# First attention: order of the scores, the router's steps and the second scaling in each engine's list

## What was changed

It reorders steps in the lists; no instruction is added or dropped. On TensorE the second half of the scores (s1) goes ahead of pt2, and the router's three matmul steps go from before v0, y and k3 to before v2, y and pt0. On ScalarE the router's copies go from before v0 and y to before v2 and k0. On VectorE the router's normalisation (part 1) goes from the end of a pass to before max2 of the next one; its top-8 chain (part 2) goes from before ynorm to before scale2; and scale2 and scale3 change places with ystats, yaggr and ynorm as shown.

```diff
--- before.py
+++ after.py
@@ -481,13 +481,13 @@
         ring = m.psum("a_ring", [P, 3, BANK])
         route = Route(nc, m, g, m.psum("r_bank", [P, BANK]))
 
-        PE = Steps(m.sem("a_pe"), ["m", "s0", "pt2", "s1", "pt3", "pv0", "pv1", "v0", "v1", "v2", "x", "v3", "y",
+        PE = Steps(m.sem("a_pe"), ["m", "s0", "s1", "pt2", "pt3", "pv0", "pv1", "v0", "v1", "v2", "x", "v3", "y",
                                    "k0", "k1", "k2", "k3", "q0", "q1", "pt0", "pt1"])
         SC = Steps(m.sem("a_act"), ["pt2", "pt3", "exp0", "pv0", "exp1", "pv1", "v0", "exp2", "v1", "exp3", "v2", "x",
                                     "v3", "y", "k0", "k1", "k2", "k3", "q0", "q1", "pt0", "pt1"])
         VE = Steps(m.sem("a_dve"), ["max0", "max1", "sub0", "sub1", "max2", "max3", "sub2", "sub3", "norm",
                                     "sum0", "sum1", "recip0", "scale0", "scale1", "sum2", "sum3", "recip1",
-                                    "ystats", "go", "yaggr", "scale2", "ynorm", "scale3"])
+                                    "scale2", "ystats", "go", "yaggr", "scale3", "ynorm"])
         PO = Steps(m.sem("a_pool"), ["y1", "y2", "g1", "g2", "x1"])
         RING = [n for n in PE.names if n[0] not in "ms"]
         RSLOTS = 3
@@ -603,8 +603,8 @@
 
                     emit = {"m": masks, "s": score, "v": proj_v, "y": out, "x": t_in, "k": proj_k, "q": proj_q}
                     for n in PE.names:
-                        if n in ("v0", "y", "k3") and routes(it - 2):
-                            route.on_tensor(pe, it - 2, ("v0", "y", "k3").index(n))
+                        if n in ("v2", "y", "pt0") and routes(it - 2):
+                            route.on_tensor(pe, it - 2, ("v2", "y", "pt0").index(n))
                         if n in RING:
                             i = RING.index(n) - RSLOTS
                             pe.wait_ge(SC.sem, SC.at(RING[i], it if i >= 0 else it - 1))
@@ -621,8 +621,8 @@
             def _(act):
                 def body(it):
                     for n in SC.names:
-                        if n in ("v0", "y") and routes(it - 2):
-                            route.on_scalar(act, it - 2, ("v0", "y").index(n))
+                        if n in ("v2", "k0") and routes(it - 2):
+                            route.on_scalar(act, it - 2, ("v2", "k0").index(n))
                         if not runs(n, it):
                             SC.skip(act, n, it)
                             continue
@@ -670,8 +670,8 @@
             def _(dve):
                 def body(it):
                     for n in VE.names:
-                        if n == "ynorm" and routes(it - 2):
-                            route.on_vector(dve, it - 2, 2)
+                        if n in ("max2", "scale2") and routes(it - 2):
+                            route.on_vector(dve, it - 2, 1 + ("max2", "scale2").index(n))
                         if not runs(n, it) or (n == "go" and not runs("y", it)):
                             VE.skip(dve, n, it)
                         elif n == "norm":
@@ -725,7 +725,6 @@
                     if routes(it - 1):
                         dve.wait_ge(PO.sem, PO.at("x1", it))
                         route.on_vector(dve, it - 1, 0)
-                        route.on_vector(dve, it - 1, 1)
 
                 over_tiles(nc.vector, body)
 
```

## The program it belongs to

```python
# sublayer 1: perceiver attention, 16 heads of 64, the queries come from the normalised x
kv_input = concatenate((layernorm(ctx), ln), axis=1);  q = ln @ Wq;  k, v = split(kv_input @ Wkv)
sim  = where(mask, einsum(q * scale, k), -max);  attn = softmax(sim)
x = x + tanh(g_xattn[0]) * layernorm(einsum(attn, v) @ Wout)
# sublayer 2: 4 of 64 experts for each token
xf = layernorm(x);  sel = sigmoid(xf @ expert_sel.T);  sel_val, sel_idx = top_k(sel, 4)
out = sum over chosen experts of gate * (relu(xf @ keys[e]) @ values[e])
x = x + tanh(g_ffn[0]) * out
# sublayers 3 and 4: a second attention on ctx, and a mixture of 32 experts with a shared one
```

## The kernel as it stood

| what | value |
|---|---|
| median of 3 runs | 1779.08 us (1778.09 to 1786.1) |
| the profiled execution's own time | 1787.23 us |
| its span | 1785.5 us |
| busy TensorE / weight loads | 1530.1 us (86%) / 1206.1 us (68%) |
| busy VectorE / ScalarE / GpSimd | 1226.5 (69%) / 893.3 (50%) / 773.5 us (43%) |

### One profiled run, no edit

The page is one execution under the profiler, slowest core; times in us unless marked ns, Lnnn a source line. Parts: engine busy times, 40 slices in busy tenths (PEclk is TensorE's granted clock), DMA queues, the critical chain, the costliest instruction groups (busy, mean ns, idle before and its releaser), DMA issues. The chain is left out here.

```text
span 1785.5 us, 52535 instructions
## 1 busy us (share of the span) xinstructions
PE 1530.1 (86%) x16560; PEld 1206.1 (68%) x16561; DVE 1226.5 (69%) x3312; ACT 893.3 (50%) x2023; POOL 773.5 (43%) x1080
## 2 busy tenths in 40 slices
PE   0799998999999895289938898889888999999999
PEld 0577777777777773289936777777765766776676
DVE  4477877787778775267306777777666777777776
ACT  0466666666666662155515555555552433433433
POOL 5034333433443344422257777777623333333333
PEclk9999999999999997699969999999998999999999
DMA  9400000000000000656610000000000000000000
GB/s 246 119 8 14 16 12 12 15 15 12 12 16 13 12 12 20 194 160 191 186 46 20 24 19 22 23 18 24 18 8 2 6 4 4 6 4 4 6 4 7
DMA packets 75838, 69.28 MB, mean 39 GB/s; under 512 B 17506, under 2 KB 63954, under 8 KB 75666
## 3 DMA queue, kind: packets, MB, share of 16 engines
q1 hardware_dynamic: 57858, 32.34, 6.6%
q0 software_dynamic: 13824, 34.89, 6.1%
q10 hardware_dynamic: 4112, 1.48, 0.3%
HBM read 41.41 MB, written 27.26 MB: 38 GB/s over the span
## 5 line engine op out<-in xcount | busy, mean ns | idle before, releaser
L1597 ACT ACTIVATE d_th<-d_g_bank 128x512 f32<-128x512 f32 (+1 forms) x160 | 85.6, 535 | 239.5 <-PE d_u_bank L1536 107.8
L1746 POOL TENSOR_TENSOR d_h<-d_a,d_wts 128x512 f32<-128x512 f32 x128 | 134.5, 1051 | 101.1 <-DVE d_a L1638 47.4
L1410 POOL DMA_INDIRECT c_fetched<-expert_outputs,c_out_rows x128 | 134.1, 1048 | 60.9 <-issue 32.2
L445 POOL DMA_INDIRECT expert_tokens<-r_kept,r_rows x128 | 128.2, 1002 | 50.1 <-issue 33.5
L1564 PE MATMUL d_y_bank<-wT,d_hT 128*128 128x128 f32 x1088 | 148.4, 278 | 0.0
L1564 PEld LDWEIGHTS d_y_bank<-wT,d_hT 128*128 128x128 f32 x1088 | 133.9, 192 | 12.7 <-issue 9.0
L1628 DVE SCALAR_TENSOR_TENSOR d_a<-d_th,d_g_bank 128x512 f32<-128x512 f32 (+1 forms) x160 | 97.0, 606 | 56.2 <-ACT d_th L1597 27.1
L738 POOL TENSOR_TENSOR a_tmp<-a_mv,eps 128x1 f32<-128x1 f32 x32 | 15.5, 485 | 275.2 <-DVE a_mv L716 271.2
L1533 PE MATMUL d_g_bank<-wT,d_xfT 128*128 128x512 f32 x256 | 132.4, 599 | 1.8 <-ACTq L66 0.9
L1536 PE MATMUL d_u_bank<-wT,d_xfT 128*128 128x512 f32 x256 | 131.6, 596 | 0.0
L593 PE MATMUL a_ring<-a_kvT,wkv 128*128 128x256 f32 x512 | 126.7, 392 | 2.0 <-ACTq L66 1.0
(11 more groups left out here) (235 smaller groups left out, 3977.8 us busy)
## 6 DMA issues: line engine op xcount, KB each, us to landing
b_rows<-expert_tokens SPq DMA_DIRECT2D x192, 64.0 KB, 2.0
expert_outputs<-b_y POOLq DMA_DIRECT2D x48, 256.0 KB, 2.9
b_values<-in_L_ffn_values_dram POOLq DMA_DIRECT2D x8, 512.0 KB, 9.3
ctx_sb<-in_ctx_dram SPq DMA_DIRECT2D x4, 512.0 KB, 7.5
x_sb<-in_x_dram SPq DMA_DIRECT2D x4, 512.0 KB, 7.7
expert_tokens<-r_kept,r_rows POOLq DMA_INDIRECT x128, 2.3
c_fetched<-expert_outputs,c_out_rows POOLq DMA_INDIRECT x128, 2.5
out_dram<-x_sb SPq DMA_DIRECT2D x32, 64.0 KB, 1.5
```

Of the source, the lines that this page charges most:

```text
L445: pool.indirect_dma_start(g["xs"], bass.IndirectOffsetOnAxis(self.rows[:, j:j + 1], 0), self.kept[:, :], None, bounds_check=E0 * REGION - ...
L1410: pool.indirect_dma_start(fetched[:, j, :], None, g["ys"], bass.IndirectOffsetOnAxis(rows_u[:, j:j + 1], 0), bounds_check=SLOTS0 * P - 1). ...
L1597: ins = act.activation(th[:, q % 2, 0:WIDTH[q]], g_bank[:, q % 2, 0:WIDTH[q]], ACT.Tanh, scale=0.5)
L1746: pool.tensor_tensor(h[:, q % 2, :].rearrange("p (e i) -> p e i", e=8), a[:, q % 2, :].rearrange("p (e i) -> p e i", e=8), wts[:, 8 * q:8 ...
```

## A guess before measuring

TensorE sets the first attention's pace; without the rank wait it needs 18.13 us a tile, VectorE 18.1 to 18.4, together about 18.5. Saving 1.24 us on some 30 tiles, 37 of 1779, gives 1742 us, between 1726 and 1762.

## On the chip

Run time went down by 2.8%.

| | before | changed |
|---|---|---|
| median | 1779.15 us (1778.09 to 1786.1, 4 runs) | 1730.49 us (1725.1 to 1734.29, 4 runs) |
| profiled execution / its span | 1787.23 / 1785.5 us | 1731.58 / 1729.8 us |
| one tile of the first attention, rank matmul to rank matmul, mean of the 200 to 600 us stretch | 19.73 us | 17.87 us |
| ratio of the times | | 0.9716, 95% interval 0.968 to 0.9753 |

What follows compares the result with a forecast made beforehand.

Steps and rivals of the forecast that it cites:

- one real stop a tile: First attention, TensorE: the rank matmul waits 1.6 us a tile for VectorE's r_sent; k3, q0 and q1 would fill it.
- the earlier top-8 chain: VectorE: the router's chain, started right after the second reciprocal, would fill the 0.97 us wait for a_y_raw.
- TensorE's need of 18.13 us: First attention: TensorE's time for a tile without the rank matmul's wait, 19.74 - 1.61 = 18.13 us.
- VectorE as the next pace: First attention: VectorE, busy 79% or 15.6 us a tile, becomes TensorE's rival for the pace; no chance given.
- VectorE's sum of 18.1 us: VectorE's tile: 16.9 us without three old waits, plus new waits of 0.7 and 0.5 us on GpSimd.
- the step to 18.5: Two engines at 18.1 to 18.4 us that wait for each other make a tile of about 18.5 us.
- three waits of VectorE: VectorE's visible waits: 0.97 us for a_y_raw, 1.03 for the router's rstd, 0.84 for the scores; removing them leaves 16.9.
- The wait for y's rstd: New VectorE wait on GpSimd, as y's statistics come after the router's chain: estimated at 0.7 us a tile.
- The wait for x_sb: New VectorE wait on GpSimd before r_stats: estimated at 0.5 us a tile.
- The wait for the scores: VectorE's old wait of 0.84 us a tile, forecast to go if the scores come early.
- The transposes behind the second half of the scores: TensorE: moving the transposes of the probabilities there should cost nothing, as their evictions only feed pv0 and pv1.
- The way to a slower kernel: ScalarE's ring evictions and router copies delay k0 and the router's chain 2 us a tile; about 1790 us; slower 0.03.

Runs made afterwards that it cites:

- the last experiment: The changed kernel with VectorE's statistics of y (ystats, yaggr) moved ahead of scale2, behind the router's top-8 chain: 1718.09 us, ratio 0.9616 to the kernel before.

## Afterwards

### Why the prediction was right, and where its sizes were off

**What bounded the kernel: right.** The prediction put TensorE ahead in the first attention, with one real stop a tile: the router's rank matmul, which waited 1.61 us for VectorE's one-hot sums in front of k3. That wait is the main cause of the measured gain. Moving the rank matmul behind k and q, with nothing else changed, shortened a tile from 19.73 to 18.10 us; the full change reached 17.87. So one moved matmul pair gives 1.63 of the 1.87 us a tile, and 31 tiles of 1.87 are 58 us, against 48.7 us between the medians (1779.15 and 1730.49 us) and 55.7 between the profiled spans.

**That the earlier top-8 chain helps: right, but not as a second gain.** With the whole reorder except the matmul's move, the wait shrank to 0.59 us and a tile took 18.43. Both parts of the change work on the same wait, so their gains of 1.63 and 1.30 us overlap.

**TensorE's need of 18.13 us: the step that failed.** The prediction subtracted the wait from the tile, 19.74 - 1.61, and kept all else. But TensorE's work also got shorter by the order alone. From the y matmuls to the transposes of the probabilities it fell by 1.92 us, 0.31 more than the wait, and moving the rank matmul alone was enough for that; with it put back between k2 and k3 the stretch took 7.46 us without its wait, against 7.14. Whether its place there or the restart after the stop costs the 0.3 us is not separated. From the masks to the product with v it fell by 0.31 us, because two groups of 64x64 matmuls are no longer parted by 128x128 transposes: with only these put back in their old order, that stretch took 3.77 us again. That kernel still made a tile in 17.87 us, so TensorE's need in the changed kernel is at most 17.56 us.

The Trainium skill, TensorEngine Tiling (Array Packing), Key Properties, says that a change of the tiling mode, not of the tile alone, drains TensorE. By that rule each change between the 64x64 and 128x128 groups costs something; the traces agree in direction, with two changes fewer and 3.46 us instead of 3.77.

**VectorE as the next pace: right.** The prediction named VectorE as the rival, and three runs show it. Putting back one VectorE wait of 1.03 us lengthened the tile by 1.03 us; shortening another by 0.27 us shortened it by 0.23; giving TensorE 0.31 us more work lengthened it by nothing.

**VectorE's sum of 18.1 us, and the step to 18.5: too long.** The sum took 16.9 us, the old tile of 19.74 less three waits of VectorE (0.97, 1.03 and 0.84 us), and added two new waits. The wait for y's rstd was put at 0.7 us and measured 0.83. The wait for x_sb was put at 0.5 us, and nothing was added: the router's statistics start 0.15 us after VectorE's instruction before them, as they did in the kernel before. The wait for the scores, counted as gone, left 0.22 us. With the measured sizes the sum is 16.9 + 0.83 + 0.22 = 17.95 us, within 0.1 of the measured tile.

GpSimd made the difference at x_sb: the two steps on y that lead to it took 0.46 and 0.52 us instead of 0.84 and 0.65. In the kernel before, the first started during VectorE's last scaling of the probabilities, and the second just after the router's product r_at, which also reads two tiles in SBUF; now the scaling comes first. With VectorE's old order kept and only the rank matmul moved, the first of them still took 0.83 us. Had both kept their length, x_sb would have come some 0.5 us later, just the wait that was forecast (an estimate from these durations; no run shows it).

Adding 0.1 to 0.4 us because two engines wait for each other was not borne out: TensorE had slack of 0.3 us, and VectorE ran near its own sum. The tile was forecast 0.63 us too long (18.5 against 17.87), 20 us over 31 tiles: a gain of 1.24 us a tile against 1.87 measured. The median, 1730.5 us, came out only 12 us under the forecast 1742. That closeness is partly luck, as the two medians lie 48.7 us apart where the tiles give 58, and in the other rounds the kernel before had a median 6 to 7 us higher.

**The transposes behind the second half of the scores: right that it costs nothing**, and in the changed kernel it gives nothing either: undone alone, the tile stayed at 17.87 us. With the rank matmul in its old place, where TensorE still stopped for it, the order of the scores was 0.31 us of the tile.

**The way to a slower kernel**, ScalarE's evictions holding up k0 and the router's chain, did not happen: from the y matmuls to the transposes, the stretch that holds k, TensorE has no wait left and takes 7.14 us. ScalarE's waits for k fell, from 65.5 us in 20 tiles to 21.4 us in 22.

### What to carry to other kernels

When a wait is removed from the engine that sets the pace, sum up the next engine's chain with its waits, and take the larger need as the tile; here that gives 17.95 us against 17.87 measured. More may be due where a chain runs through both engines and back within a tile. The kernel with all of the change but the rank matmul's move had such a chain (y, logits, top 8, rank): VectorE waited 0.52 us for the logits and TensorE 0.59 us for r_sent, and the tile of 18.43 us was longer than in the changed kernel, where neither waited there. That this coupling is the reason was not tested by itself.

Subtracting a wait gives only an upper bound of what the first engine needs, since a stop in the middle of a run of matmuls cost some 0.3 us beyond the wait. And when two edits aim at one wait, each may take most of it alone: try the smallest first.

### What the runs showed of the hardware

GpSimd's elementwise steps depend on what VectorE does beside them. The product a_gy of 128x128 took 0.835 us (median of 20) where it started during VectorE's a_probs scaling, a product of two tiles in SBUF, and 0.456 us (median of 23) where it started while VectorE was reading PSUM. The one-column a_rstd took 0.567 us alone and 0.907 us beside the scaling. The delays, 0.38 and 0.34 us, are no longer than what was left of VectorE's instruction (0.52 us for the a_gy at 407.92 in the kernel before, 0.47 us for the a_rstd at 412.64 in the last experiment):

```profile
407.76 0.68 DVE L702 TENSOR_TENSOR a_probs<-a_probs,a_rsum 128x512 f32<-128x512 f32 x1
...
407.92 0.84 POOL L748 TENSOR_TENSOR a_gy<-a_y,gain_o 128x128 f32<-128x128 f32 x1 [1.93 <-DVE a_y L721]
...
408.75 0.42 DVE L424 TENSOR_TENSOR r_at<-r_onehot,r_pos 128x256 f32<-128x256 f32 x1
408.84 0.65 POOL L750 TENSOR_TENSOR a_gy<-a_gy,bias_o 128x128 f32<-128x128 f32 x1
```

VectorE can be the one that is slowed. Its product r_at, two tiles in SBUF, took 0.42 us where it started before GpSimd's step on a_gy (408.75, in the lines above), and 0.51 us in the changed kernel, where it started at 415.50 while GpSimd's a_gy of 415.27 still had 0.23 us to run.

The Trainium skill, SBUF — State Buffer, Who interferes with whom, says that a VectorE instruction with two SBUF inputs contends with a GpSimd instruction that reads SBUF, that the shared ports are an exclusive lock, and that the issue order decides who blocks. These runs agree: it is this pair that slows, the one that started later is the one that takes longer (GpSimd's second step took 0.65 us behind r_at's start, and 0.46 us with only the rank matmul moved, where it started ahead of r_at), and the a_gy that started beside VectorE's PSUM reads took 0.456 us. A short GpSimd step hidden under a VectorE product is therefore hidden only in part.

On TensorE, a stop for a small matmul pair between the third and fourth group of k matmuls cost some 0.3 us beyond the wait itself (7.46 against 7.14 us). Two 64x64 groups parted by 128x128 transposes took 0.31 us more than the same groups side by side (3.77 against 3.46 us).
